# Biases of a 16-expert layer moved into spare rows of the weight tiles, with ones in the operand

### What is the reference?

```python
t = xf * jax.lax.rsqrt(jnp.mean(xf * xf, axis=-1, keepdims=True) + EPS) * scale
g = t @ gate_w.T + gate_b
vals, idx = jax.lax.top_k(g, K)                       # E = 16, K = 4, H = I = 192
w = jax.nn.softmax(vals, axis=-1) / K
h = jnp.einsum('th,ehf->tef', t, w1) + b1             # 192 -> 384
x_glu, x_lin = jnp.split(h, 2, axis=-1)
x_glu = jnp.minimum(x_glu, 7.0)
x_lin = jnp.clip(x_lin, -7.0, 7.0)
h = x_glu * jax.nn.sigmoid(1.702 * x_glu) * (x_lin + 1.0)
y = jnp.einsum('tei,eih->teh', h, w2) + b2            # 192 -> 192
out = jnp.einsum('teh,te->th', y, full_w) * K
```

### Which lines change?

The fourth and fifth matmul of a product had the same operand, with the last 64 rows' high part on partitions 0 to 63 and their low part on 64 to 127; the fourth took it against the high weights, the fifth against the low ones, whose partitions 64 to 127 held the same 64 rows of low weights once more. The change puts the high bias of expert e on partition 64 of that tile and the low bias on partition 96, and gives the fifth matmul an operand of its own (a fourth slice of `xk` and `hk`): the last 64 high rows again, and ones on partitions 64 and 96. The sixth matmul, `pick`, `own_row`, `BR` and its preparation go.

- The weights' split gets 32 more pieces of one row each (16 experts, two products), behind the others.
- For `xk`, VectorE makes the copy of 64x128 in the place where it made `pick`, after ScalarE's copy of the same block (`doubled`, in place of `picked`). The ones are written once.
- For `hk`, ScalarE takes the new slice from PSUM, where the ones come from the transposed `h`, and then copies 64x128 from it into the slice for the fourth matmul, whose other half VectorE's second subtraction fills, once this copy is made.
- The added 1 of the linear half moves from the bias to the clipping instruction.

```diff
@@ -132,13 +132,16 @@
 
     CH, SLOTS = 512, 4
 
-    def __init__(self, nc, stack, ctx, prefix, jobs):
+    def __init__(self, nc, stack, ctx, prefix, jobs, rows=()):
         self.nc, self.pieces = nc, []
         for src, hi, lo in jobs:
             p, n = src.shape
             for c in range(0, n, self.CH):
                 m = min(self.CH, n - c)
-                self.pieces.append((src[:, c:c + m], hi[:, c:c + m], lo[:, c:c + m], p, m))
+                self.pieces.append((src[:, c:c + m], hi[:, c:c + m], lo[:, c:c + m], slice(0, p), m))
+        self.whole = len(self.pieces)
+        for src, hi, lo, p0 in rows:
+            self.pieces.append((src, hi, lo, slice(p0, p0 + 1), src.shape[1]))
         self.stage = ctx.enter_context(nc.sbuf_tensor(f"{prefix}_stage", [P, self.SLOTS, self.CH], F32))
         self.loaded = [stack.new(f"{prefix}_loaded{j}") for j in range(self.SLOTS)]
         self.high = stack.new(f"{prefix}_high")
@@ -149,18 +152,20 @@
             j = k % self.SLOTS
             if k >= self.SLOTS:
                 sp.wait_ge(self.low, k - self.SLOTS + 1)
-            sp.dma_start(self.stage[0:p, j, 0:m], src).then_inc(self.loaded[j], 16)
+            sp.dma_start(self.stage[p, j, 0:m], src).then_inc(self.loaded[j], 16)
 
     def round(self, act):
         for k, (src, hi, lo, p, m) in enumerate(self.pieces):
             j = k % self.SLOTS
             act.wait_ge(self.loaded[j], 16 * (k // self.SLOTS + 1))
-            self.nc.scalar.copy(hi, self.stage[0:p, j, 0:m]).then_inc(self.high, 1)
+            if k == self.whole:
+                act.wait_ge(self.low, self.whole)
+            self.nc.scalar.copy(hi, self.stage[p, j, 0:m]).then_inc(self.high, 1)
 
     def subtract(self, eng):
         for k, (src, hi, lo, p, m) in enumerate(self.pieces):
             eng.wait_ge(self.high, k + 1)
-            eng.tensor_tensor(lo, self.stage[0:p, k % self.SLOTS, 0:m], hi.bitcast(F32),
+            eng.tensor_tensor(lo, self.stage[p, k % self.SLOTS, 0:m], hi.bitcast(F32),
                               ALU.subtract).then_inc(self.low, 1)
 
 
@@ -960,7 +965,7 @@
     return isinstance(it, int) and it * WAYS_S + m < n
 
 
-def routing(nc, stack, io, pre, experts, k, blocks, row_ids, table, own_row, jobs, gates):
+def routing(nc, stack, io, pre, experts, k, blocks, row_ids, table, own_row, jobs, gates, bias_rows=()):
 
 
 
@@ -998,7 +1003,7 @@
         placed = Signal(nc, stack, f"{pre}_rt_placed", 2, 4)
         taken = Signal(nc, stack, f"{pre}_rt_taken", 1, 4, credit=True)
         gates_loaded, stored = stack.new(f"{pre}_rt_gatesloaded"), stack.new(f"{pre}_rt_stored")
-        split = SplitWeights(nc, stack, ctx, f"{pre}w", jobs)
+        split = SplitWeights(nc, stack, ctx, f"{pre}w", jobs, bias_rows)
         block = ctx.enter_context(nc.Block())
         if gates:
             gate = sb("gate", [P, GROUPS, E])
@@ -1140,7 +1145,8 @@
             in_passes = of[0:1, :].rearrange("o (n w) -> o n w", w=WAYS_S)
             V.tensor_copy(by_pass[:, :, late:late + WAYS_S], in_passes)
             V.tensor_copy(by_pass[:, 1:, 0:late], in_passes[:, 0:-1, WAYS_S - late:])
-            planned.of(V.tensor_scalar(own_row[:, :], of[0:64, :], pad[0:64, 2:3], None, ALU.is_equal))
+            if own_row is not None:
+                planned.of(V.tensor_scalar(own_row[:, :], of[0:64, :], pad[0:64, 2:3], None, ALU.is_equal))
 
             dve.wait_ge(taken.sem, taken.now(GK // 4 - 1, 3))
             planned.of(V.tensor_scalar(more[:, :], ps[:, 5, 0:blocks], 0.0, float(ROWS // 2), ALU.is_gt, ALU.mult))
@@ -1173,36 +1179,35 @@
 
     pre, E, blocks, W_ = "b", E_B, BLK_B, WAYS_S
     HE = D
+    ONE = D2
     with ExitStack() as ctx:
         sb = lambda n, shape, dt=F32: ctx.enter_context(nc.sbuf_tensor(f"{pre}_sb_{n}", shape, dt))
         sig = lambda n, per=1, step=1: Signal(nc, stack, f"{pre}_{n}", per, W_, step)
         row_ids, table = sb("rowids", [P, blocks], I32), sb("table", [1, blocks // W_ * BlockExperts.ROW], I32)
-        own_row = sb("ownrow", [64, blocks])
         W1 = sb("W1", [P, 2, 2, E, 2 * HE], F32R)
         W2 = sb("W2", [P, 2, 2, E, D], F32R)
-        BR = sb("BR", [64, 2 * HE + D], F32R)
-        stage = sb("stage", [E, 2 * HE + D])
-        routing(nc, stack, io, pre, E, K_B, blocks, row_ids, table, own_row, [
+        routing(nc, stack, io, pre, E, K_B, blocks, row_ids, table, None, [
             (io["b_w1"].rearrange("p a n -> p (a n)"), W1[:, 0].rearrange("p a e n -> p (a e n)"),
              W1[:, 1].rearrange("p a e n -> p (a e n)")),
             (io["b_w2"].rearrange("p a n -> p (a n)"), W2[:, 0].rearrange("p a e n -> p (a e n)"),
-             W2[:, 1].rearrange("p a e n -> p (a e n)"))], True)
+             W2[:, 1].rearrange("p a e n -> p (a e n)"))], True,
+            [(io["b_bias"][e:e + 1, cols], W[ONE:ONE + 1, 1, 1, e, :], W[ONE + 32:ONE + 33, 1, 1, e, :], ONE)
+             for W, cols in ((W1, slice(0, 2 * HE)), (W2, slice(2 * HE, 2 * HE + D))) for e in range(E)])
         ident, ident_r = sb("ident", [P, P]), sb("identr", [P, P], F32R)
-        pick = [sb(f"pick{j}", [64, P], F32R) for j in range(W_)]
         X = [sb(f"X{j}", [P, 3, P], F32R) for j in range(W_)]
         own = [sb(f"own{j}", [P, 1], I32) for j in range(W_)]
-        xk = [sb(f"xk{j}", [P, 3, P], F32R) for j in range(3)]
-        hk = [sb(f"hk{j}", [P, 3, P], F32R) for j in range(3)]
+        ones_r = sb("onesr", [P, P])
+        xk = [sb(f"xk{j}", [P, 4, P], F32R) for j in range(3)]
+        hk = [sb(f"hk{j}", [P, 4, P], F32R) for j in range(3)]
         glu, lin, sg = ([sb(f"{n}{j}", [P, HE]) for j in range(3)] for n in ("glu", "lin", "sg"))
         h = [sb(f"h{j}", [P, 2 * P]) for j in range(3)]
         y = [sb(f"y{j}", [P, D]) for j in range(3)]
         ps = ctx.enter_context(nc.psum_tensor(f"{pre}_ps", [P, 8, 512], F32))
-        consts, identity, setup = (stack.new(f"{pre}_{n}") for n in ("consts", "identity", "setup"))
-        split = stack.new(f"{pre}_split")
-        owned, picked = sig("owned"), sig("picked")
+        identity, setup, ones = (stack.new(f"{pre}_{n}") for n in ("identity", "setup", "ones"))
+        owned, doubled = sig("owned"), sig("doubled")
         gathered = [Signal(nc, stack, f"{pre}_gathered{j}", 1, 1, 16) for j in range(W_)]
         stored = [Signal(nc, stack, f"{pre}_stored{j}", 1, 2, 16) for j in range(3)]
-        x_t, x_c, up, h_t, h_h, h_l = (sig(n, per) for n, per in (("xt", 1), ("xc", 1), ("up", 1), ("ht", 1), ("hh", 1), ("hl", 2)))
+        x_t, x_c, up, h_t, h_h, h_l = (sig(n, per) for n, per in (("xt", 1), ("xc", 1), ("up", 1), ("ht", 1), ("hh", 2), ("hl", 2)))
         cut_g, cut_l, gate, mixed, hidden = sig("cutg"), sig("cutl"), sig("gate"), sig("mixed"), sig("hidden")
         down, out = sig("down"), sig("out")
         block = ctx.enter_context(nc.Block())
@@ -1210,7 +1215,6 @@
 
         @block.sync
         def _(sp):
-            sp.dma_start(stage[:, :], io["b_bias"]).then_inc(consts, 16)
             with sp.Fori(0, blocks // W_) as it:
                 for u in range(W_):
                     sp.wait_ge(out.sem, out.now(it, u))
@@ -1245,9 +1249,7 @@
 
         @block.scalar
         def _(act):
-            act.wait_ge(consts, 16)
-            act.wait_ge(setup, W_ + 5)
-            nc.scalar.copy(BR[0:E, :], stage[:, :]).then_inc(split, 1)
+            act.wait_ge(setup, W_ + 3)
 
             def step(it, u, there):
                 m = u - 2
@@ -1256,8 +1258,10 @@
                     if not among_first(it, m, 3):
                         act.wait_ge(down.sem, down.now(it, m - 3))
 
-                    nc.scalar.copy(hk[m % 3][:, 0:3:2, :], ps[:, HB + m % 2, 0:2 * P].rearrange("p (a n) -> p a n", a=2)
+                    nc.scalar.copy(hk[m % 3][:, 0:4:3, :], ps[:, HB + m % 2, 0:2 * P].rearrange("p (a n) -> p a n", a=2)
                                    ).then_inc(h_h.sem, 1)
+                    act.wait_ge(h_h.sem, h_h.now(it, m, 1))
+                    nc.scalar.copy(hk[m % 3][0:D2, 2, :], hk[m % 3][0:D2, 3, :].bitcast(F32)).then_inc(h_h.sem, 1)
                 if there(u):
                     act.wait_ge(cut_g.sem, cut_g.now(it, u))
                     if not among_first(it, u, 3):
@@ -1268,7 +1272,7 @@
                     act.wait_ge(x_t.sem, x_t.now(it, m))
                     if not among_first(it, m, 3):
                         act.wait_ge(up.sem, up.now(it, m - 3))
-                    nc.scalar.copy(xk[m % 3][:, :, :], ps[:, XB + m % 2, 0:3 * P].rearrange("p (a n) -> p a n", a=3)
+                    nc.scalar.copy(xk[m % 3][:, 0:3, :], ps[:, XB + m % 2, 0:3 * P].rearrange("p (a n) -> p a n", a=3)
                                    ).then_inc(x_c.sem, 1)
                 m = u - 4
                 if there(m):
@@ -1285,14 +1289,16 @@
             for j in range(W_):
                 nc.vector.memset(X[j][:, :, :].bitcast(F32), 0.0).then_inc(setup, 1)
             for j in range(3):
```

(61 more changed lines are left out.)

### What did one profiled run look like?

How to read it: one execution, slowest core, us unless ns; L and a number is a source line. 1 busy time by engine, 2 the same in 40 slices (tenths; PEclk the granted TensorE clock), 3 DMA queues, 4 the chain that set the end, 5 groups by cost and what they waited for, 6 DMA issues and landing times. The chain is left out here.

```text
span 4610.8 us, 64268 instructions
## 1 busy us (share of the span) xinstructions
PE 2836.8 (62%) x17186; PEld 2300.1 (50%) x17187; DVE 3033.7 (66%) x6792; ACT 1194.8 (26%) x2560; POOL 1680.2 (36%) x1823
## 2 busy tenths in 40 slices
PE   4656666665639699999942535353343525256999
PEld 3545555554525477777731424243342415145888
DVE  5676676667679766666648685868677786755222
ACT  2222222222220244344421222222222122122333
POOL 1221232123250344444433434343443434344443
PEclk8676666667655799999975756676665656566999
DMA  1100000000030233333320202020101101042221
GB/s 47 37 0 36 36 25 11 36 36 7 29 111 6 58 95 97 96 95 97 93 87 3 56 0 55 0 55 9 46 19 36 34 21 48 7 61 73 67 67 46
DMA packets 137307, 211.54 MB, mean 46 GB/s; under 512 B 33655, under 2 KB 99465, under 8 KB 137192
## 3 DMA queue, kind: packets, MB, share of 16 engines
q0 software_dynamic: 39168, 101.51, 8.5%
q1 hardware_dynamic: 98024, 108.92, 7.7%
HBM read 143.43 MB, written 71.63 MB: 47 GB/s over the span
## 5 line engine op out<-in xcount | busy, mean ns | idle before, releaser
L1239 POOL DMA_INDIRECT b_sb_X<-rows_b,b_sb_own x264 | 329.9, 1250 | 237.8 <-POOL b_sb_own L1236 223.5
L2118 PE MATMUL c_ps<-c_sb_W,c_sb_yh 128*128 128x192 f32 (+1 forms) x256 | 82.6, 416 | 494.0 <-DVE c_sb_yl L1939 494.0
L1734 POOL DMA_INDIRECT c_sb_e<-slot_rows,c_sb_ownslots x288 | 329.7, 1145 | 101.0 <-issue 84.9
L229 PE MATMUL c_ps<-c_sb_ident,c_sb_nb 128*128 128x128 f32 x192 | 49.0, 405 | 459.1 <-DVE c_sb_nb L222 362.4
L1344 PE MATMUL b_ps<-b_sb_W,b_sb_xk 128*128 x1320 | 300.8, 358 | 36.5 <-DVE b_sb_pick L1317 35.6
L2118 PEld LDWEIGHTS c_ps<-c_sb_W,c_sb_yh 128*128 128x128 f32 (+1 forms) x256 | 55.1, 268 | 516.9 <-issue 512.8
L125 PE MATMUL c_ps<-c_sb_pk,c_sb_W 128*128 128x512 f32 x960 | 276.3, 440 | 14.0 <-DVE c_sb_pk L245 14.0
L229 PEld LDWEIGHTS c_ps<-c_sb_ident,c_sb_nb 128*128 128x128 f32 x192 | 33.2, 206 | 467.3 <-DVE c_sb_nb L222 368.8
L550 DVE SCALAR_TENSOR_TENSOR a_sb_acc<-a_sb_xin,a_sb_cols,a_sb_acc 128x992 f32<-128x992 f32 x216 | 244.9, 1179 | 12.4 <-ACT a_sb_acc L709 11.9
L1344 PEld LDWEIGHTS b_ps<-b_sb_W,b_sb_xk 128*128 128x128 f32 x1320 | 216.7, 189 | 65.6 <-issue 43.8
L1513 DVE TENSOR_TENSOR d_sb_hl<-d_ps,d_sb_hh 128x768 fp32r<-128x768 f32 x66 | 63.2, 957 | 271.8 <-ACT d_sb_hh L1496 271.8
(11 more groups left out here) (388 smaller groups left out, 8814.1 us busy)
## 6 DMA issues: line engine op xcount, KB each, us to landing
slot_rows<-b_sb_y SPq DMA_DIRECT2D x264, 96.0 KB, 1.6
a_sb_xin<-x SPq DMA_DIRECT2D x18, 780.0 KB, 6.2
rows_b<-a_sb_xs SPq DMA_DIRECT2D x16, 768.0 KB, 3.7
bw_stage<-b_w SPq DMA_DIRECT2D x36, 256.0 KB, 2.9
base<-a_sb_hb SPq DMA_DIRECT2D x16, 384.0 KB, 2.3
c_sb_hb<-base SPq DMA_DIRECT2D x16, 384.0 KB, 7.8
rows_d<-c_sb_hb SPq DMA_DIRECT2D x16, 384.0 KB, 2.8
rows_d<-c_sb_yh SPq DMA_DIRECT2D x16, 384.0 KB, 2.5
```

The lines of the kernel that those rows point to most:

```text
L229: nc.tensor.transpose(ps[:, b0, g * P:(g + 1) * P], src[:, g, 0:P], ident[:, :])
L1239: nc.gpsimd.indirect_dma_start(X[j][:, :, :].rearrange("p a n -> p (a n)").bitcast(F32), None, io["rows_b"], bass.IndirectOffsetOnAxis(own ...
L1734: nc.gpsimd.indirect_dma_start(ye[u][r], None, io["slot_rows"], bass.IndirectOffsetOnAxis(own_slots[u][:, r:r + 1], 0), bounds_check=P * B ...
L2118: last = nc.tensor.matmul(out, a, b, start=n == 0, stop=n == 5)
```

### How long did it take before?

| | |
|---|---|
| median of 3 runs | 4605.01 us (4599.14 to 4613.88) |
| the profiled execution | span 4610.8 us |
| TensorE matmul / weight load busy | 2836.8 us (62%) / 2300.1 us (50%) |
| VectorE / ScalarE / GpSimd busy | 3033.7 / 1194.8 / 1680.2 us |
| the up product's five matmuls (L1344, xk) | x1320, 300.8 us |
| the down product's five (L1344, hk) | x1320, 206.5 us |
| the bias matmuls (L1347) | x528, 208.7 us |
| `pick` (L1317) | x264, 57.9 us |
| gathers of the blocks (L1239) | x264, 329.9 us |
| from 1600 to 2300 us of the span | TensorE 95% busy at granted clock 1.00, VectorE 62%, ScalarE 40%, GpSimd 48% |

### What did the forecast say?

The prediction took TensorE to bound the blocks at 3.03 us, and after the change a copy-to-xk loop of 2.53, 2.62 with the pause; 0.41 us times 264 saves 108 us, giving 4498 us, range 4455 to 4550.

### What happened to the run time?

The edit saved 1.1% of the run time.

The changed kernel took 4558.27 us (median of 4, 4547.3 to 4564.26), the kernel before 4602.08 us (median of 4): a ratio of 0.9889, 95% interval 0.9862 to 0.9916, so about 1% faster (the two medians are 43.8 us apart, a ratio of 0.9905, inside that interval). The forecast was 4498 us, and its range ended at 4550.

What follows compares the result with a forecast made beforehand.

Steps and rivals of the forecast that it cites:

- TensorE set the pace of the blocks: In the pipeline of 264 blocks, TensorE was taken as the limit: 3.03 us a block, 2.89 of it its own work.
- The bias matmuls are worth 0.65 us a block: On TensorE's path, the bias matmul was put at 0.37 us for the up product and 0.28 for the down product.
- A new loop of copy, glu, sigmoid and xk holds a block to 2.53 us: VectorE's copy waits for ScalarE's xk, closing a loop of 2.43 us, with some 0.1 us for hand-offs.
- The pause between passes grows the mean to 2.62 us a block: TensorE's pause for register loads, 0.14 us a block, was expected to be only partly absorbed, raising 2.53 to 2.62.
- The bias rows are hidden in the routing: The 32 bias pieces of the weights' split fall in the routing and were expected to be hidden there.
- The way to a slower kernel, half clock throughout: TensorE, no longer filled, gets half its clock: some 3.6 us a block, 4755 us; slower by over 0.3% had chance 0.05.
- The sum: Over the pipeline's blocks, a saving of 0.41 us times 264, 108 us, for a predicted time of 4498 us.

### Why the change brought 44 us and not 108

**What the measured outcome comes from.** The kernel went from 4602.1 to 4558.3 us. Taking the two bias matmuls out of the kernel before, and nothing else, brings it to 4453.9 us: they were worth 148 us, 144 of them in the pipeline. The change gets rid of them, but its pipeline is only 51 us shorter, and its routing is 16.5 us longer, since 32 one-row pieces of bias go through GpSimd. What it gives back in the pipeline comes from two things. A new copy on VectorE, which waits for ScalarE's copy of the same block, holds a block to 2.46 us; with that one wait taken out of the changed kernel it takes 4454.9 us, 103 us less. And at each start of a pass TensorE, which now has gaps between its blocks, stands still for 1.6 us while it reads the experts into registers; with these reads taken out of the loop of the changed kernel and the wait left in, it takes 4465.3 us, 93 us less, where the same edit saves the kernel before 39 us. No run leaves out both, and the two amounts do not add up to one loss: each alone comes near the 93 us that the pipeline is short of the 144. Of the two, the forecast had the first and missed the second.

**TensorE set the pace of the blocks: right.** The prediction gave it 2.89 us of work a block; the kernel before runs its steps 2.88 us apart, and with the reads of the experts into registers taken out of its loop, TensorE shows 100 us busy in 100, and the steps stay 2.88 us.

**The bias matmuls are worth 0.65 us a block: too small.** They were priced by the distance of their starts to the next work, 0.37 and 0.28 us. With them removed, the steps are 2.07 to 2.13 us apart, 0.75 to 0.81 us less. This did not enter the sum, since the loop held the block above either figure.

**A new loop of copy, glu, sigmoid and xk holds a block to 2.53 us: right, measured 2.46.** The prediction added the distance from the copy's place to glu, glu's length, and the distance from the sigmoid's start to xk's end, 2.43 us, and 0.1 for hand-offs. The next copy starts 2.45 us after the last, released by xk. Taking the wait away brings the steps to about 2.05 us while the work on every engine stays, so it is the loop and not the load of any one engine.

**The pause between passes grows the mean to 2.62 us a block: this step failed.** The prediction took the idle time of the kernel before, 0.14 us a block or 0.82 a pass, as the price of reading the experts into registers, and expected the slack of TensorE to take some of it in. The changed kernel's mean is 754.1 / 264 = 2.86 us, and 754.1 less 264 times 2.62 is 62 us. Six steps of 2.46 would be 14.8 us a pass and it takes 17.1: 2.3 us, against 0.5 that the prediction allowed. The idle time of the kernel before was only what stuck out of the read. The trace has the reads themselves, one at a boundary of the kernel before and one at a boundary of the changed kernel (PEldq is TensorE's sequencer; min/median/max length in ns, then the start in us):

```profile
L951 PEldq TENSOR_LOAD <-b_sb_table x1: 847/847/847, 2007.9 to 2007.9; - x1
```
```profile
L956 PEldq TENSOR_LOAD <-b_sb_table x1: 852/852/852, 2002.3 to 2002.3; - x1
```

In both kernels a read takes 0.85 us, and the next matmul starts 1.5 to 1.6 us after the read's start, at every boundary between 1580 and 2170 us. What differs is where the read starts. In the kernel before it is at 2007.9 us, while TensorE still has matmuls to do until 2008.6; so about 0.7 us are covered and 0.85 us are seen, at this boundary as at the others. In the changed kernel TensorE has caught up with its instructions: its down product had just waited for VectorE, and the read starts at 2002.3 us, 0.06 us after the last matmul has ended. Nothing is covered, and TensorE is idle 1.64 us:

```profile
2001.44 0.81 PE L1352 MATMUL b_ps<-b_sb_W,b_sb_hk 128*128 x5 [0.17 <-DVE b_sb_hk L1337]
2003.90 1.96 PE L1352 MATMUL b_ps<-b_sb_W,b_sb_xk 128*128 x5 [1.64 <-DVE b_sb_xk L1324]
```

The second number of the last row shows the rest of the price: the five matmuls take 1.96 us and not 1.13, as the granted clock was at its lower level (1.2 GHz). That happens in every second pass or so, not in each. The first up product of four passes in a row:

```profile
2226.42 1.13 PE L1352 MATMUL b_ps<-b_sb_W,b_sb_xk 128*128 x5 [1.64 <-DVE b_sb_xk L1324]
...
2242.95 1.14 PE L1352 MATMUL b_ps<-b_sb_W,b_sb_xk 128*128 x5 [1.63 <-DVE b_sb_xk L1324]
...
2259.46 1.79 PE L1352 MATMUL b_ps<-b_sb_W,b_sb_xk 128*128 x5 [1.59 <-DVE b_sb_xk L1324]
...
2276.98 1.96 PE L1352 MATMUL b_ps<-b_sb_W,b_sb_xk 128*128 x5 [1.64 <-DVE b_sb_xk L1324]
```

The first two passes last 16.53 and 16.51 us, the third, with the lower clock, 17.52 us. Of the 40 passes between 1594.4 and 2277.0 us, 20 take 16.5 to 16.6 us and 20 take 17.5 to 17.7 us; over the pipeline the mean granted clock is 0.95. This divides the price. With the reads taken out of the loop the steps are 2.47 us apart, 14.8 us for six, and the clock is 1.00. The pause alone brings a pass to 16.5 us, 1.7 us more, some 71 us in the 42 passes of the loop; the lower clock adds 1.1 us in 20 of them, some 21 us. Together that is 92 of the 93 us measured. In the kernel before, a pass takes 18.21 us with the reads, and without them six steps of 2.88, 17.3 us. That is 0.9 us, or 39 us in 42 passes, and the clock is 1.00 in both. So of the 54 us by which the reads cost the changed kernel more, some 33 are the longer pause and 21 the clock. Without the reads in either kernel, the change is worth 98 us, close to the 108 forecast.

The Trainium skill, on the page "Advanced Engine Details and Errata", section "Sequencer and Instruction Queues", says that the sequencer pushes an engine instruction into a queue, in which it waits until it can start, and that it executes a control instruction itself. The trace agrees: in the kernel before the read starts 0.7 us before the matmuls ahead of it have ended, and in the changed kernel, where none are left, 0.1 us after.

**The bias rows are hidden in the routing: this step failed too.** The prediction put the 32 pieces at nothing and gave no row for it. ScalarE and GpSimd did have room: ahead of the pipeline of the kernel before they stood idle for 163 and 158 us. What it missed is that GpSimd's work slows VectorE, which sets the routing's length. While GpSimd subtracts a one-row piece, VectorE's steps take 1.02 and 1.10 us instead of 0.28 and 0.41; and a piece of one row and 384 values occupies GpSimd about 1.0 us, not far below the 1.25 us of a piece of 128 rows and 512 values. The routing went from 217.7 to 234.2 us, and without the 32 pieces it takes 217.5 us. The pieces' price in whole time, some 13 us, lies within the spread of the runs; the stretch in the trace is what shows it.

The Trainium skill's "GPSIMD Engine Reference", section "Key points", says that GpSimd shares its SBUF interfaces with VectorE, and that there is contention with VectorE instructions that have two SBUF inputs or run in a mode that uses both ports. The trace agrees that there is contention: 0.28 us becomes 1.02 while GpSimd has a subtraction in flight. Which of the two kinds these instructions are, no run shows.

**The way to a slower kernel, half clock throughout, did not come,** but a small part of it did: 20 of 40 passes had the lower clock for a while, and lost 1.1 us each.

**The sum.** Forecast: 0.41 us times 264, 108 us; the median before less 108 is 4497 us, where the prediction says 4498. The traces show 51.2 us saved in the pipeline and 16.5 lost in the routing. The two profiled executions also differ by 20.7 us in phases that the change doesn't touch, which is the spread of single executions; the medians differ by 43.8 us.

### What carries over to other kernels?

When an operand comes from another engine's output instead of from data that was ready long ago, follow the chain of in-order engines once round and compare the length of that loop with the step of the engine that sets the pace. The idle time seen at a pause for register reads is its price for a filled engine only: if the change leaves gaps in that engine's work, book the whole length from the read's start to the next instruction, and look for a lower clock after it. And work put on an engine that is free is not free if it slows a neighbour that sets the end: count its instructions, not its bytes.

### What was not expected of the hardware?

- Within one kernel, pauses of TensorE of 1.59 to 1.68 us were followed by a stretch at the lower clock in 20 passes of 40 and by none in the other 20. With the same pause it was 16 passes of 40 in the kernel before without its bias matmuls (a pass of 15.7 us and not 14.5), and 8 of 40 in the changed kernel with the copy's wait taken out (15.3 and not 14.1). Pauses of 0.85 us in the kernel before, and gaps that left TensorE idle 12% of the time without a long pause, left the clock at 1.00. What decides from pass to pass was not found.
- GpSimd's subtraction of one row of 384 values takes about 1.0 us, and VectorE's routing steps, otherwise 0.28 and 0.41 us, stretch to 1.02 and 1.10 us beside it.
- Reading twelve registers from SBUF takes 0.85 us, and the next matmul starts 1.5 to 1.6 us after the read's start, so that 0.85 to 1.68 us of TensorE's time are idle. Where a semaphore wait follows the read, the profile names that semaphore's engine, though it was done over 3 us earlier.
